# Cross-attention with units paired on the two 64-row halves, and the value matmuls of a pair two steps behind

### What is the reference?

```python
v = (values @ Wv.T).reshape(n, -1, H, D)          # H = 16, D = 16
k = (keys @ Wk.T).reshape(n, -1, H, D)
q = (query @ Wq.T).reshape(n, q_len, H, D)
energy = jnp.einsum('nqhd,nkhd->nhqk', q, k) / jnp.sqrt(jnp.float32(D))
energy = jnp.where(mask == 0, jnp.float32(-1e+20), energy)
attn = jax.nn.softmax(energy, axis=-1)
out = jnp.einsum('nhqk,nkhd->nqhd', attn, v).reshape(n, q_len, E)
return out @ Wo.T + bo
```

### What was edited?

In the cross-attentions a step takes two units, whose heads lie in the upper and the lower 64 rows of one chunk. Their scores are four half-height matmuls of 256 columns each, alternating between the halves and writing to two banks, after both masks. The masked copies of keys go from 8 to 4 per chunk, each keeping one head of either half. At an even step s PE does the scores of s and s+1, the transposition of s-3, the values of s-6 and s-5, and the transposition of s-2. Four transposed units are held instead of two, and output projection, copy of the outputs and residual come two steps later. DVE still takes one unit at a time, in the order of before, and the sums are inverted unit by unit.

```diff
         if cross:
-            return [(lanes * (u // 2) + 2 * n + u % 2, u // 2, 0) for n in range(UH)]
+            return [(UH * u + n, u // 2, 64 * (u % 2)) for n in range(UH)]
...
+    turned_held = 4 if cross else 2
+    late = 2 if cross else 0
...
-        kT = sb("kT", [P, qc, lanes, G, keys] if cross else [P, qc, G, keys])
+        kT = sb("kT", [P, qc, UH, G, keys] if cross else [P, qc, G, keys])
...
-        probsT = sb("probsT", [P, 2, UH, P])
+        probsT = sb("probsT", [P, turned_held, UH, P])
...
+                if cross:
+                    nc.tensor.matmul(bank[:], core.ident16[:], mask_neg[:, b:b + 1, :].broadcast_to([P, UH, P]), start=True, stop=False)
+                    return
                 heads_here = unit_heads(u)
-                if cross:
-
-                    h, c, _ = heads_here[0]
-                    nc.tensor.matmul(bank[:], core.ident16[:], mask_neg[:, b:b + 1, :].broadcast_to([P, UH, P]), start=True, stop=False)
-                    nc.tensor.matmul(bank[:], qT[:, c, b * P:(b + 1) * P], kT[:, c, u % 2:lanes:2, b, :], start=False, stop=True).then_inc(score_full, 1)
-                    return
...
+            def score_pair(g, s):
+
+                b, u = divmod(s, per_window)
+                scores(g, s)
+                scores(g, s + 1)
+                for n in (0, 2):
+                    for half in range(2):
+                        _, c, row = unit_heads(u + half)[n]
+                        rows = slice(row, row + 64)
+                        mm = nc.tensor.matmul(score[(s + half) % ring][:, n:n + 2, :], qT[rows, c, b * P:(b + 1) * P], kT[rows, c, n:n + 2, b, :],
+                                              start=False, stop=(n == 2))
+                        if n:
+                            mm.then_inc(score_full, 1)
...
-                pe.wait_ge(probsT_ready, g * units + s + 1)
+                pe.wait_ge(probsT_ready, g * units + s + (2 if cross else 1))
                 bank = free(pe, tag, g) if nth == 0 else pv[pv_turns.bank(tag)]
                 if cross:
-                    c, odd = divmod(u, 2)
-                    for n, (h, _, _) in enumerate(unit_heads(u)):
-                        mm = nc.tensor.matmul(bank[32 * n:32 * n + 32, c * P:(c + 1) * P], v[:, b, h // 2, 2 * odd:2 * odd + 2, :].rearrange("p a e -> p (a e)"),
-                                              probsT[:, s % 2, n, :], start=(odd == 0), stop=(odd == 1))
+
+                    nth += 1
+                    c = u // 2
+                    for odd in range(2):
+                        for n in range(4):
+                            mm = nc.tensor.matmul(bank[32 * n:32 * n + 32, c * P:(c + 1) * P], v[:, b, 4 * c + n, 2 * odd:2 * odd + 2, :].rearrange("p a e -> p (a e)"),
+                                                  probsT[:, (s + n // 2) % turned_held, 2 * (n % 2) + odd, :], start=(odd == 0), stop=(odd == 1))
...
+            def paired_body(g, more):
+                for s in range(0, units + 6, 2):
+                    if s < units:
+                        score_pair(g, s)
+                    if 0 <= s - 3 < units:
+                        turn_probs(g, s - 3)
+                    if s >= 6:
+                        weigh(g, s - 6)
+                    if 0 <= s - 2 < units:
+                        turn_probs(g, s - 2)
+                    if more and s == units + 2:
+                        queries(g + 1)
+                    if more and s == units:
+                        transposes(g + 1)
+                    if more and s == units + 4:
+                        keys_of(g + 1)
+                    if window_at(s, 7) is not None:
+                        out_project(g, window_at(s, 7))
+                if more:
+                    values(g + 1, range(G // 2))
+                out_project(g, G - 1)
+                if more:
+                    values(g + 1, range(G // 2, G))
...
-                    for n in range(lanes):
+                    for n in range(UH):
                         cp = nc.scalar.activation(kT[:, c, n, :, :], src, ACT.Copy, scale=w["lane"][:, n:n + 1])
...
-                    if part_at(s, 4) is not None:
-                        copy_outputs(g, *part_at(s, 4))
+                    if part_at(s, 4 + late) is not None:
+                        copy_outputs(g, *part_at(s, 4 + late))
...
-                    for n in range(lanes):
+                    for n in range(UH):
                         cp = nc.vector.tensor_scalar(kT[:, c, n, :, :], src, w["lane"][:, n:n + 1], None, ALU.mult)
...
-                nc.vector.tensor_copy(probsT[:, s % 2, :, :], pT[:]).then_inc(probsT_ready, 1)
+                nc.vector.tensor_copy(probsT[:, s % turned_held, :, :], pT[:]).then_inc(probsT_ready, 1)
...
             def invert_sums(g, s):
+                n = 1
...
-                    if window_at(s, 6) is not None:
-                        residual(g, window_at(s, 6))
+                    if window_at(s, 6 + late) is not None:
+                        residual(g, window_at(s, 6 + late))
...
-    c["lane"] = (row[:, None] // 16 == np.arange(8)[None, :]).astype(np.float32)
+    c["lane"] = (row[:, None] // 16 % UH == np.arange(UH)[None, :]).astype(np.float32)
```

More of the change, by code:

```diff
@@ L547, in weigh @@
                         h, _, row = unit_heads(u)[n]
-                        mm = nc.tensor.matmul(bank[row:row + dh, cols[n % 2]], v[:, b, h, :], probsT[:, s % 2, n, :],
+                        mm = nc.tensor.matmul(bank[row:row + dh, cols[n % 2]], v[:, b, h, :], probsT[:, s % turned_held, n, :],
                                               start=True, stop=True)
@@ L575, in first @@
                     pe.wait_ge(mem_out_ready, 1)
+            def paired_body(g, more):
[21 more added lines that the diff above has]
+                    values(g + 1, range(G // 2, G))
             def body(g, more):
+                if cross:
+                    return paired_body(g, more)
                 for s in range(units + 4):
@@ L657, in body @@
             def body(g, more):
-                for s in range(units + 4):
+                for s in range(units + 4 + late):
                     if s < units:
@@ L786, in copy_probs @@
                 dve.wait_ge(pT_full, g * units + s + 1)
-                nc.vector.tensor_copy(probsT[:, s % 2, :, :], pT[:]).then_inc(probsT_ready, 1)
+                nc.vector.tensor_copy(probsT[:, s % turned_held, :, :], pT[:]).then_inc(probsT_ready, 1)
             def invert_sums(g, s):
+                n = 1
                 b = s // per_window
-                dve.wait_ge(probs_ready, (g * units + s + 1) * UH)
-                if s >= held:
-                    dve.wait_ge(normed, g * units + s - held + 1)
+                dve.wait_ge(probs_ready, (g * units + s + n) * UH)
+                if s + n - 1 >= held:
+                    dve.wait_ge(normed, g * units + s + n - held)
+                at = slice(s % held, s % held + n)
                 if cross and pair_mask:
-                    nc.vector.reciprocal(rsum[:, s % held, :], rsum[:, s % held, :]).then_inc(recip_ready, 1)
-                    dve.wait_ge(recip_ready, g * units + s + 1)
-                    nc.vector.tensor_scalar(rinv[:, s % held, :], rsum[:, s % held, :], keep[:, b:b + 1], None, ALU.mult).then_inc(rinv_ready, 1)
+                    nc.vector.reciprocal(rsum[:, at, :], rsum[:, at, :]).then_inc(recip_ready, n)
+                    dve.wait_ge(recip_ready, g * units + s + n)
+                    nc.vector.tensor_scalar(rinv[:, at, :], rsum[:, at, :], keep[:, b:b + 1], None, ALU.mult).then_inc(rinv_ready, n)
                     return
-                nc.vector.reciprocal(rinv[:, s % held, :], rsum[:, s % held, :]).then_inc(rinv_ready, 1)
+                nc.vector.reciprocal(rinv[:, at, :], rsum[:, at, :]).then_inc(rinv_ready, n)
             def copy_memory(g, b):
@@ L1639, in program @@
         l0a, l0x, l0f, l1a, l1x, l1m = (Loads(core, n) for n in ("l0a", "l0x", "l0f", "l1a", "l1x", "l1m"))
-        lane = core.sb("lane", [P, 8], F32)
+        lane = core.sb("lane", [P, UH], F32)
         l0x.add(lane[:], d["lane"])
```

### What did one profiled run look like?

One profiled execution on the slowest core, in us unless ns is written; L12 is line 12 of the kernel. 1 busy time (PEld: TensorE's weight loads), 2 busy tenths in 40 slices (PEclk: granted clock), 3 DMA queues, 4 the chain that ended last, 5 costly groups with the idle time before them and its releaser, 6 DMA issues. The chain is left out here.

```text
span 2924.4 us, 53328 instructions
## 1 busy us (share of the span) xinstructions
PE 2587.2 (88%) x17322; PEld 1891.0 (65%) x17323; DVE 1551.6 (53%) x3325; ACT 1258.8 (43%) x4594; POOL 865.3 (30%) x862
## 2 busy tenths in 40 slices
PE   5988878899888997999999999878988967999998
PEld 3555555454447785677766777644444436999998
DVE  5565656666664333454455445556777774333332
ACT  2343435655653322433343334346656653333332
POOL 2343432432432321221122112232332302333333
PEclk8989899999999998999999999989999987999999
DMA  4000000000000001000000000040000034777775
GB/s 170 0 0 0 0 12 22 11 11 22 11 1 1 0 0 33 1 0 0 0 0 0 0 0 0 1 150 16 8 8 16 0 118 141 199 198 198 199 198 147
DMA packets 75390, 138.30 MB, mean 47 GB/s; under 512 B 18657, under 2 KB 49249, under 8 KB 74817
## 3 DMA queue, kind: packets, MB, share of 16 engines
q1 hardware_dynamic: 59520, 110.22, 11.3%
q0 software_dynamic: 15808, 27.30, 5.0%
HBM read 119.55 MB, written 17.96 MB: 47 GB/s over the span
## 5 line engine op out<-in xcount | busy, mean ns | idle before, releaser
L648 ACT ACTIVATE l1a_probs<-l1a_score,l1a_negmax 128x144 f32<-128x144 f32 x512 | 187.1, 383 | 336.0 <-DVE l1a_negmax L783 336.0
L1536 PE MATMUL tile_h<-tile_rowsT,x_res 128*128 128x128 f32 x2272 | 267.2, 276 | 1.3 <-DVE tile_rowsT L1584 1.3
L1536 PEld LDWEIGHTS tile_h<-tile_rowsT,x_res 128*128 128x128 f32 x2272 | 261.5, 193 | 1.9 <-issue 1.9
L400 POOL TENSOR_TENSOR l1x_probs<-l1x_probs,l1x_rinv 128x512 f32<-128x512 f32 x128 | 133.1, 1040 | 301.5 <-DVE l1x_rinv L797 301.5
L648 ACT ACTIVATE l1x_probs<-l1x_score,l1x_negmax 128x128 f32<-128x128 f32 x512 | 180.5, 375 | 93.2 <-DVE l1x_negmax L783 93.2
L1573 ACT ACTIVATE tile_hid_high<-tile_h 128x512 fp32r<-128x512 f32 x142 | 84.9, 598 | 314.0 <-PE tile_h L1536 314.0
L648 ACT ACTIVATE l0x_probs<-l0x_score,l0x_negmax 128x128 f32<-128x128 f32 x512 | 180.5, 375 | 90.1 <-DVE l0x_negmax L783 89.9
L398 POOL TENSOR_TENSOR l1a_mem_probs<-l1a_probs,l1a_rinv 128x64 f32<-128x64 f32 x128 | 37.4, 292 | 612.5 <-DVE l1a_rinv L799 612.2
L400 POOL TENSOR_TENSOR l0x_probs<-l0x_probs,l0x_rinv 128x512 f32<-128x512 f32 x128 | 132.3, 1039 | 280.1 <-DVE l0x_rinv L799 280.1
L1505 POOL DMA_INDIRECT out<-tile_res,moe_put x71 | 113.0, 1592 | 268.4 <-DVE tile_res L1604 265.4
L1549 PE MATMUL tile_y<-moe_w_high,tile_hid_high 128*128 x568 | 165.0, 290 | 0.0
(11 more groups left out here) (314 smaller groups left out, 7030.0 us busy)
## 6 DMA issues: line engine op xcount, KB each, us to landing
x_res<-in_moe_w SPq DMA_DIRECT2D x71, 1024.0 KB, 5.2
moe_w<-in_moe_w POOLq DMA_DIRECT2D x8, 1024.0 KB, 16.8
l0x_ctx<-in_ctx SPq DMA_DIRECT2D x8, 512.0 KB, 3.9
l1x_ctx<-in_ctx SPq DMA_DIRECT2D x8, 512.0 KB, 3.8
out<-x_res SPq DMA_DIRECT2D x1, 4096.0 KB, 13.7
moe_table<-route_xn SPq DMA_DIRECT2D x1, 4096.0 KB, 15.5
x_res<-in_x SPq DMA_DIRECT2D x1, 3584.0 KB, 16.6
l0x_mask_words<-in_key_mask SPq DMA_DIRECT2D x8, 256.0 KB, 4.0
```

The source lines that it names most:

```text
L400: nc.gpsimd.tensor_tensor(own, own, by.broadcast_to([P, UH, P]), ALU.mult).then_inc(normed, 1)
L648: nc.scalar.activation(probs[:, s % held, n, :], score[s % ring][:, n, 0:keys], ACT.Exp, bias=negmax[:, s % held, n:n + 1], accum_out=rsum ...
L1536: mm = nc.tensor.matmul(h_ps[half][:, f * P:(f + 1) * P], w1[:, k % 2, c, at:at + P], rowsT[:, k % 2, c, :], start=(c == 0), stop=(c == DC ...
```

### How fast was the old version?

| | before |
|---|---|
| median of three runs | 2929.87 us (2926.7 to 2931.35) |
| the profiled execution: its time, its span | 2926.21 us, 2924.4 us |
| busy PE, PEld, DVE, ACT, POOL | 2587.2, 1891.0, 1551.6, 1258.8, 865.3 us |
| granted TensorE clock, mean | 0.96 |
| first and last scores matmul of the first cross-attention | 454.3 and 867.4 us |
| first and last scores matmul of the second | 1932.2 (its weight load) and 2347.9 us |
| inverse of the sums, first stage | one instruction of 170 ns |
| inverse of the sums, second stage | two instructions, 170 and 229 ns |

### What was expected?

The prediction took the loop through VectorE to set the steady period. Steady part 2 us more, group boundaries 24 less, longer drain 10 more: about 12 us less, 2918 us, range 2878 to 2952.

### Did it help?

The kernel now needs 0.76% more time.

The changed kernel took 2949.9 us (median of 4 runs, 2949.22 to 2956.66) against 2929.44 us before in the same sessions: 1.0076 times the time, 95% interval 1.0058 to 1.0093. It is slower by about 20 us. The profiled execution took 2949.51 us, its span is 2947.7 us.

What follows compares the result with a forecast made beforehand.

Steps and rivals of the forecast that it cites:

- the loop through VectorE: Steady part of both cross-attentions: VectorE's loop sets the period, about 3.85 us per pair in the first, 4.05 in the second.
- half-height scores would partly overlap: Cross-attention scores: the two row halves run partly together, 1.07 us per pair instead of 1.71.
- The boundary: Between groups: masked key copies halve from 5.36 us and TensorE's waits shrink; about 1.5 us in 16 groups, 24 us less.
- The end of a group: Longer drain of a group, with values two steps behind, gives back perhaps 10 us.
- the sum itself: Whole kernel: 2 us more, 24 less, 10 more, about 12 us less, 2918 us.
- The strongest way to the other side: Loop through VectorE grows by 0.3 us in 128 pairs and eats the gain: about 2956 us; chance of slower 0.28.

### Why was the prediction wrong?

The forecast was 12 us faster, and the kernel came out 20 us slower.

The main cause of the outcome is TensorE's clock. The change takes work from TensorE and leaves it waiting in longer pieces, at the start of each group for the first probabilities and at its end for VectorE, and behind those waits the granted clock fell to half. Before, its mean was 1.00 over seven groups of either stage; in the changed kernel it was 0.95 and 0.92. A group at the full clock takes 55.10 us in the second stage. In the first, where every group has a fall, it would take 53.0 us: 19.64 for the end (from the last pair's mask to the next group's keys' projection) and 7.86 for the projections behind it, and 25.50 for what stands ahead of the end, read where the second stage ran the first one's sequence, with its second inversion instruction left out (the same waits of 2.04 and 0.37 us). Seven of each make 757 us, a little less than the 764 of before; the trace has 797, so by this sum 40 us are the clock's. With extra matmuls put into the waits, which shorten no chain, the clock stayed at 1.00 and the kernel took 2923.5 us, 26 us less than the changed one and 0.2% less than before. It would be less still if the extra matmuls did not lengthen the start of a group, by about 1.1 us in the first stage (26.58 instead of 25.50) and 0.5 in the second.

The Trainium skill, page "TensorE: Matmul & The Clock Gate", section "HAM oscillation — how this bites in real kernels", prices such falls at half of the time spent at the lower clock. An estimate by that rule, from 0.05 of 389 us and 0.08 of 408 us missing in the mean clock, is 52 us. The traces come to 40; part of the time at the lower clock TensorE was waiting, as long as in a group without a fall (2.23 us at the end of a group in either).

Step by step:

- That the loop through VectorE, and not TensorE's work, would set the steady period, was right. It was put at 3.85 us a pair in the first stage and 4.05 in the second; it measured 3.66 and about 3.94 (1945.38 to 1949.32 between two pairs' scores). The hand-overs were sized too long: the maximum starts 0.10 us behind the next instruction of TensorE, and the inversion 0.61 behind the maximum. The second inversion instruction adds 0.28 us to each pair.
- That half-height scores would partly overlap was right, and the size too: 1.07 us a pair, as estimated. The exact hit is luck: the 64-row scores of 144 columns that it was scaled from take 0.70 us from start to start of the next row (1501.15 to 1501.85 in the kernel before), which by columns would give 1.24.
- The boundary was right: the step from the keys' projection to the next group's first mask went from 9.49 to 7.85 us, 1.6 instead of the 1.5 forecast. It was counted for sixteen groups, and fourteen have a successor: 23 us.
- The end of a group was mis-sized. It was to give back about 10 us in all; to the keys' projection a group took 12.88 us before (from the last unit's mask) and 19.64 after (from the last pair's, at the full clock) in the first stage, 13.20 and 20.20 in the second, about 96 us in fourteen groups. Most of that is work that only moved there, as the start and steady part fell from 32.07 to 25.50 us and from 32.02 to 27.05, about 81 us. With the boundary's 23 us the three leave about 8 us of gain in these groups. The starts of the two stages, up to their first mask, were 7 us shorter (15.58 instead of 17.90 and 14.15 instead of 19.20). About 2.7 of these are clock, an estimate from the same projections at the start of the second stage, which ran longer at half the clock before. The chains alone thus come to about 12 us of gain, the size that was forecast; as it comes from terms much larger on both sides, the agreement is luck.
- The step that failed is the sum itself: every duration was taken at the full clock of the rows before, in a schedule whose TensorE was said to wait where it had not waited. The clock had no term in it, and it cost 40 us. The strongest way to the other side was named as a longer loop through VectorE; the loop was shorter, and the time went to the clock.

The second stage lost more (20 us, the first 4, from its first transposition to the next stage's first matmul) because its second inversion instruction makes each wait of TensorE in the loop 0.65 us, where the first stage's is 0.37. With that instruction left out of the second stage the kernel took 2932.2 us, 18 us less, and the seven groups of that stage 382.2 us instead of 407.8: by the parts of its groups, 15 us of that were chain and 11 clock.

### What carries over to other kernels?

When a change takes work off TensorE and leaves the pace to another engine, price the clock as well: look for the waits that become longer, and ask what stands behind them in a chain, because that is what runs at half the clock. Read the granted clock of the stretch that was changed, not the mean of the whole span (0.96 and 0.944 here, for 1.00 against 0.92 in the second stage). An idle stretch that brings the clock down can be filled with matmuls that nobody reads, and a shortened chain can lose its gain to the clock again: with the next group's normalisation spread over the steps, the ends of the first stage's groups were 1.3 us shorter and their starts 1.3 us longer.

### What did the runs show of the hardware?

A lower clock needed no long pause. It came behind waits of at most 2.3 us each, at the start of the first stage's groups behind a single one of 2.04 us. In the kernel before, waits of up to 1.6 us in the same groups were followed by none. The same instructions with the same waits met it in one group and not in another (1.90 us and 1.03 us for the same output projection), and the same 2.04 us at the start of a group were followed by a fall in the first stage of the changed kernel and by none in the second stage with one inversion instruction. Whether such falls also widen the spread of a kernel's times is not shown: ten runs with the second inversion instruction left out lie 5 us apart, with a fall in every traced group, and 24 runs of the kernel before, whose traced groups have a clock of 0.99 or more, lie 11 us apart.
